# Values weighed in four 64x64 tiles, a new order of the steps, and x in runs of four pixels

## What was changed

Values of a chunk stand in v_tok without the zeros, and weigh_values handles a whole chunk at once: 64 matmuls of 64x64 weights with 33 columns in place of 32 of 128x64 with 66 columns, in four tiles; its output goes to two banks by window parity, and normalize_o follows that split, both its parts after all of weigh_values. In a turn, values(i+2) comes ahead of weigh_values(i), scores(i+1) ahead of the transposes of i, and move_o ahead of the second exponential. For chunks 3 to 7 x is loaded so that a partition receives four neighbouring pixels in one run of 1 KB (before: runs of 256 B), and is transposed by 16 matmuls with 64x64 tiles of the identity. ACT moves the values of a chunk in one activation in place of two. Statistics of x1 of late chunks and some waits are moved to other places. The core of the diff:

```diff
+    x_fours = x.rearrange("b r (g four) c -> b (r g) (four c)", four=4)
...
+    def long_pieces(sbuf, pair, row, batches=(0, 1)):
+
+        half = P // 2
+        spans = [(P * row - half, 0, P)] if row else [(P * ROWS - half, 0, half), (0, half, half)]
+        for b in batches:
+            for src, dst, n in spans:
+                yield x_fours[2 * pair + b, src:src + n], sbuf[dst:dst + n, b]
...
-        v_bd = [sb(f"v_bd{u}", [P, 2, WP, HEADS, 2, DS]) for u in range(V_BUFS)]
+
+        v_tok = [sb(f"v_tok{u}", [P, 2, WP, HEADS, DS]) for u in range(V_BUFS)]
...
+        def ot_bank(i):
+            return o1_bank if i != CHUNKS - 2 else qk_bank[:, 1]
...
+            def transpose_long(i):
+
+                pe.wait_ge(x_landed[i], transfers(loaded(i) % ROWS))
+                for px in range(4):
+                    for m in range(2):
+                        for half in range(2):
+                            b, rows = (m + half) % 2, slice(half * HALF, (half + 1) * HALF)
+                            by_column = x_bank(i)[b * C:(b + 1) * C, half].rearrange("c (g four) -> c four g", four=4)
+                            last = pe.matmul(by_column[:, px], by_fours(i)[rows, b, px * C:(px + 1) * C], ident[rows, rows],
+                                             start=True, stop=True)
+                last.then_inc(xt_done, 1)
...
-            def weigh_values(i, half):
+            def weigh_values(i):
+
                 if i == 0:
-                    pe.wait_ge(ones_set, 2 * V_BUFS)
+                    pe.wait_ge(ones_set, V_BUFS)
                 if i == 1:
-                    pe.wait_ge(v1_moved, 4)
+                    pe.wait_ge(v1_moved, 2)
                 else:
-                    pe.wait_ge(v_moved, 2 * (i if i else 1))
-                pe.wait_ge(exp_done, 2 * i + half + 1)
-                if i:
-                    pe.wait_ge(o_ready, 2 * i - 1)
-                by_window = o_bank[half][:, 0:NW * DS].rearrange("p (w2 b h d) -> p w2 b h d", w2=2, b=2, d=DS)
-                for h in range(HEADS):
+                    pe.wait_ge(v_moved, max(i, 1))
+                if i < CHUNKS - 1:
+                    pe.wait_ge(ot_moved, i) if i else pe.wait_ge(v1_moved, 2)
+                else:
+                    pe.wait_ge(o_ready, 2 * i)
+                for half in range(2):
+                    pe.wait_ge(exp_done, 2 * i + half + 1)
                     for b in range(2):
-                        for t2 in range(2):
-                            last = pe.matmul(by_window[t2 * Q:(t2 + 1) * Q, :, b, h],
-                                             probs_t[i % 2][:, half, t2 * HEADS + h, b * Q:(b + 1) * Q],
-                                             v_bd[i % V_BUFS][:, b, 2 * half + t2, h], start=True, stop=True)
+                        for h in range(HEADS):
+                            for m in range(2):
+                                for w2 in range(2):
+                                    t2, rows = (m + w2) % 2, slice(w2 * HALF, (w2 + 1) * HALF)
+                                    at = ((b * 2 + half) * HEADS + h) * DS
+                                    last = pe.matmul(o_bank[w2][t2 * Q:(t2 + 1) * Q, at:at + DS],
+                                                     probs_t[i % 2][rows, half, t2 * HEADS + h, b * Q:(b + 1) * Q],
+                                                     v_tok[i % V_BUFS][rows, b, 2 * half + t2, h], start=True, stop=True)
                 last.then_inc(pv_done, 1)
...
                 if 0 < i <= LATE:
                     pe.wait_ge(o_ready, 2 * i - 1)
                     transpose_x(CHUNKS - LATE + i - 1)
-                if i:
-                    transpose_scores(i, 0)
                 if i in (GN_X, GN_X1):
                     pe.wait_ge(o_ready, 2 * i - 1)
                     group_moments(*((0, 1) if i == GN_X else (1, 0)))
                 scores(i + 1)
+                if i:
+                    transpose_scores(i, 0)
+                    transpose_o(i - 1)
                 transpose_scores(i, 1)
                 if i:
-                    transpose_o(i - 1)
-                else:
-                    pe.wait_ge(v1_moved, 4)
+                    values(i + 2)
                 if 0 < i <= LATE:
                     pe.wait_ge(xt_moved, CHUNKS - LATE + i)
                 if i in (GN_X, GN_X1):
                     pe.wait_ge(gn_step, GN_STEPS * (2 if i == GN_X else 3))
-                weigh_values(i, 0)
-                if i < CHUNKS - 3:
+                weigh_values(i)
+                if i == 0:
                     values(i + 2)
-                if i:
+                else:
                     if i == 1:
                         pe.wait_ge(params_out, PARAMS_OUT)
                     project(i - 1)
-                weigh_values(i, 1)
-                if i == CHUNKS - 3:
-                    values(i + 2)
...
-                values = pt_bank if i == 0 else qk_bank if i == CHUNKS - 1 else s_bank
-                for w2 in range(2):
-                    half = slice(w2 * HALF, (w2 + 1) * HALF)
-                    act.activation(v_bd[i % V_BUFS][half].rearrange("p b t h w d -> p b (t h) w d")[:, :, :, w2, 0:D],
-                                   values[half, :, 0:HT].rearrange("p b (n d) -> p b n d", d=D),
-                                   ACT.Identity).then_inc(v_moved, 1)
+                values = pt_bank if i == 0 else s_bank
+                act.activation(v_tok[i % V_BUFS][:].rearrange("p b t h d -> p b (t h) d")[:, :, :, 0:D],
+                               values[:, :, 0:HT].rearrange("p b (n d) -> p b n d", d=D), ACT.Identity).then_inc(v_moved, 1)
...
                     exponentials(i, 0)
                 move_q(i + 2)
                 if i:
+                    if i <= LATE:
+                        move_x(CHUNKS - LATE + i - 1)
+                    move_k(i + 2, 0)
                     exponentials(i, 0)
-                if 0 < i <= LATE:
-                    move_x(CHUNKS - LATE + i - 1)
-                move_k(i + 2, 0)
-                exponentials(i, 1)
+                if i == 0:
+                    move_k(i + 2, 0)
                 if i:
                     move_o(i - 1)
+                exponentials(i, 1)
                 move_k(i + 2, 1)
                 move_values(i + 2)
...
-            def normalize_o(i, half):
-                dve.wait_ge(pv_done, 2 * i + half + 1)
-                o = o_bank[half][:, 0:NW * DS].rearrange("p (n h d) -> p n h d", h=HEADS, d=DS)
-                rec = rec_sum[i % 2][:, half].rearrange("p (n h) -> p n h", h=HEADS)
-                dve.reciprocal(rec, o[:, :, :, D]).then_inc(rec_ready, 1)
-                dve.wait_ge(rec_ready, 2 * i + half + 1)
-                dve.tensor_tensor(o_tok[i % 2][:, :, :, half].rearrange("p w2 b h d -> p (w2 b) h d"), o[:, :, :, 0:D],
-                                  rec.unsqueeze(3).to_broadcast([P, 4, HEADS, D]), ALU.mult).then_inc(o_ready, 1)
+            def normalize_o(i, w2):
+                if w2 == 0:
+                    dve.wait_ge(pv_done, i + 1)
+                o = o_bank[w2][:, 0:NW * DS].rearrange("p (n d) -> p n d", d=DS)
+                rec = rec_sum[i % 2][:, w2]
+                dve.reciprocal(rec, o[:, :, D]).then_inc(rec_ready, 1)
+                dve.wait_ge(rec_ready, 2 * i + w2 + 1)
+                dve.tensor_tensor(o_tok[i % 2][:, w2].rearrange("p b half h d -> p (b half h) d"), o[:, :, 0:D],
+                                  rec.unsqueeze(2).to_broadcast([P, NW, D]), ALU.mult).then_inc(o_ready, 1)
 
...
             for i in range(CHUNKS - 1):
                 if i:
+                    normalize_o(i - 1, 0)
                     normalize_o(i - 1, 1)
+                if i in (GN_X, GN_X1):
+                    group_variance(*((0, 1) if i == GN_X else (1, 0)))
                 if 2 <= i < CHUNKS - 2:
                     x1_statistics(i - 2)
-                if i in (GN_X, GN_X1):
-                    group_variance(*((0, 1) if i == GN_X else (1, 0)))
+                if i == CHUNKS - 2:
+                    add_residual(i - 2)
                 add_bias(i + 1, 0)
+                if i == CHUNKS - 2:
+                    find_max(i + 1, 0)
                 add_bias(i + 1, 1)
-                find_max(i + 1, 0)
+                if i < CHUNKS - 2:
+                    find_max(i + 1, 0)
                 find_max(i + 1, 1)
-                normalize_o(i, 0)
-                if i == CHUNKS - 2:
-                    normalize_o(i, 1)
-                if i:
+                if 0 < i < CHUNKS - 3:
                     if i == 1:
                         dve.wait_ge(params_out, PARAMS_OUT)
                     add_residual(i - 1)
...
             i = CHUNKS - 1
             dve.wait_ge(params_row, PARAMS_ROW)
             dve.wait_ge(mask_made, 1)
+            normalize_o(i - 1, 0)
+            normalize_o(i - 1, 1)
+            add_residual(i - 2)
             move_f(0)
-            x1_statistics(i - 3)
             normalize_o(i, 0)
```

(110 more changed lines are left out.)

7 lines of the change are left out of this document (removed).

## The computation

```python
def _gn(v, G=32, eps=1e-5):        # groups of 2 channels, over all pixels of a batch
    g = v.reshape(B_, H_, W_, G, C_ // G)
    m, s = jnp.mean(g, axis=(1, 2, 4), keepdims=True), jnp.var(g, axis=(1, 2, 4), keepdims=True)
    return ((g - m) / jnp.sqrt(s + eps)).reshape(v.shape)
# step 1: attention in shifted 8x8 windows, 2 heads of 32
x  = jnp.roll(_gn(x), (-4, -4), axis=(1, 2)), cut into windows of 64 pixels
q, k, v = xw @ W_qkv + b_qkv
sim = q @ k.T * 32 ** -0.5 + rel_pos[:, ri, rj]; sim = where(mask, -inf, sim)
out = softmax(sim) @ v @ W_out + b_out              # windows put back, rolled by (4, 4)
x1 = x + out
# step 2: attention along each row
f, g, h = _gn(x1) @ Wf + bf, _gn(x1) @ Wg + bg, _gn(x1) @ Wh + bh
y = x1 + sigmoid(f @ g.T) @ h
```

## Where the time went without the edit

| what | value |
|---|---|
| time, median of 3 runs | 171.37 us (170.36 to 172.46) |
| the profiled execution's own time | 171.57 us |
| span in its trace | 169.8 us |
| PE busy | 157.1 us (93%) |
| DVE busy | 134.5 us (79%) |
| ACT busy | 113.1 us (67%) |
| POOL busy | 90.6 us (53%) |
| granted PE clock | 1.00 throughout |
| HBM read, written | 4.52 MB, 4.19 MB |

### One profiled run, no edit

The page is one execution under the profiler, slowest core; times in us unless marked ns, Lnnn a source line. Parts: engine busy times, 40 slices in busy tenths (PEclk is TensorE's granted clock), DMA queues, the critical chain, the costliest instruction groups (busy, mean ns, idle before and its releaser), DMA issues.

```text
span 169.8 us, 8333 instructions
## 1 busy us (share of the span) xinstructions
PE 157.1 (93%) x3632; PEld 120.2 (71%) x3632; DVE 134.5 (79%) x306; ACT 113.1 (67%) x195; POOL 90.6 (53%) x171
## 2 busy tenths in 40 slices
PE   4877899999999999999999999999999999999990
PEld 4856686777678677777767776787668687877680
DVE  0457898999999797797779899799899877776751
ACT  2443889798778779779777867865844654646350
POOL 8999825843856964674485478557131653130000
PEclk9999999999999999999999999999999999999999
DMA  6996960000000000000000000000004344434434
GB/s 132 217 178 137 232 152 13 13 13 0 4 4 0 4 4 4 4 0 4 4 6 0 4 4 0 4 4 0 4 19 111 77 106 99 109 84 113 108 89 124
DMA packets 35765, 9.26 MB, mean 55 GB/s; under 512 B 35696, under 2 KB 35696, under 8 KB 35728
## 3 DMA queue, kind: packets, MB, share of 16 engines
q1 hardware_dynamic: 32768, 7.94, 21.6%
q10 hardware_dynamic: 2640, 0.66, 2.0%
q0 software_dynamic: 320, 0.12, 0.4%
HBM read 4.52 MB, written 4.19 MB: 51 GB/s over the span
## 4 chain that ended last, share of the span: by engine, by line
PE 66%; DVE 14%; SPq 5%; POOL 4%; ACT 4%; issue 3%; DMA 2%; POOLq 0%
PE s_bank L528 9%; PE pt_bank L561 8%; PE o_bank L579 8%; PE qk_bank L505 7%; SPq L297 5%; PE pt_bank L726 5%; PE o_bank L668 5%; PE pt_bank L713 4%; PE qk_bank L684 4%; PE s_bank L698 4%; PE s_bank L548 3%; PE pt_bank L606 3%; PE o_bank L590 3%; DVE scores_s L963 2%; DMA x_in<-in_x_dram 2%
## 5 line engine op out<-in xcount | busy, mean ns | idle before, releaser
L438 POOL TENSOR_TENSOR scores_s<-scores_s,row_max 128x512 f32<-128x512 f32 x32 | 32.8, 1045 | 33.9 <-DVE row_max L968 33.9
L963 DVE TENSOR_TENSOR scores_s<-s_bank,score_bias 128x512 f32<-128x512 f32 x32 | 20.7, 686 | 9.5 <-PE s_bank L528 9.3
L866 ACT ACTIVATE g_bd<-o_bank,bias_fg 32x256 f32<-32x256 f32 x30 | 14.0, 467 | 17.5 <-DVE f_bd L1000 17.1
L820 ACT ACTIVATE probs_t<-pt_bank 128x512 f32<-128x512 f32 x32 | 19.0, 596 | 7.9 <-PE pt_bank L561 7.9
L579 PEld LDWEIGHTS o_bank<-v_bd,probs_t 128*64 128x64 f32 x512 | 17.6, 137 | 8.4 <-issue 7.7
L805 ACT ACTIVATE k_bd<-qk_bank,bias_k_bd,head_mask 128x512 f32<-128x512 f32 x30 | 23.4, 784 | 0.0
L431 POOL TENSOR_SCALAR x1n<-image,rstd,shift 128x512 f32<-128x512 f32 x16 | 12.3, 772 | 19.2 <-PE qk_bank L684 19.1
L579 PE MATMUL o_bank<-v_bd,probs_t 128*64 128x66 f32 x512 | 22.1, 228 | 0.2 <-ACT o_t L825 0.2
L561 PE MATMUL pt_bank<-ident,scores_s 128*128 128x128 f32 x128 | 20.5, 285 | 0.6 <-POOL scores_s L438 0.6
L968 DVE TENSOR_REDUCE row_max<-scores_s 128x8 f32<-128x512 f32 x32 | 20.4, 676 | 0.0
L561 PEld LDWEIGHTS pt_bank<-ident,scores_s 128*128 128x128 f32 x128 | 13.6, 141 | 8.1 <-POOL scores_s L438 5.1
(11 more groups left out here) (122 smaller groups left out, 297.1 us busy)
## 6 DMA issues: line engine op xcount, KB each, us to landing
out_dram<-y_out SPq DMA_DIRECT2D x27, 128.0 KB, 2.4
x_in<-in_x_dram SPq DMA_DIRECT2D x24, 128.0 KB, 3.3
x_in<-in_x_dram ACTq DMA_DIRECT2D x4, 128.0 KB, 4.4
x_in<-in_x_dram SPq DMA_DIRECT2D x8, 64.0 KB, 2.6
out_dram<-y_out SPq DMA_DIRECT2D x8, 64.0 KB, 1.7
out_dram<-y_out ACTq DMA_DIRECT2D x1, 128.0 KB, 2.4
rel_run<-in_L_conv_rel_pos_dram POOLq DMA_DIRECT2D x4, 28.2 KB, 5.5
bias_qkv<-in_L_conv_b_qkv_dram POOLq DMA_DIRECT2D x6, 0.2 KB, 2.6
```

What stands on the lines that cost most here:

```text
L438: pool.tensor_tensor(p, p, row_max[i % 2][:, half].unsqueeze(2).to_broadcast([P, NW, Q]), ALU.subtract).then_inc(s_shifted, 1)
L820: act.activation(probs_t[i % 2][:, half].rearrange("p t q -> p (t q)"), pt_bank[:, half], ACT.Exp).then_inc(exp_done, 1)
L866: act.activation(g_bd[i % 2][f_rows], rows[g_rows], ACT.Identity, bias=bias_fg[g_rows, :]).then_inc(g_moved, 1)
L963: dve.tensor_tensor(scores_s[i % 2][:, half].rearrange("p (t2 w) k -> p t2 (w k)", t2=2), s_bank[:, half].rearrange("p (t2 x) -> p t2 x", ...
```

## Expected

The prediction took PE to bound the second stage, at about 5.96 us a turn, with the new order closing a loop. Its terms: 171.4 + 3 - 5 = 169.4; it predicted 169.0 us, range 163.5 to 173.5.

## Measured

New time over old: 1.052, so slower.

The changed kernel takes 179.94 us (median of 4, 179.29 to 180.96) against 170.99 us of the kernel before on the same chip; the ratio is 1.052, with a 95% interval of 1.047 to 1.057. It is slower by 9 us. Its span in the trace is 179.2 us, against 169.8.

What follows compares the result with a forecast made beforehand.

Steps and rivals of the forecast that it cites:

- a loop of PE and DVE closes, 6.1 to 6.3 us a turn: Second stage: bias, values, weighing, projection, residual, division, statistics and next bias wait in a circle, 6.1 to 6.3 us against 5.96.
- Twelve turns lose about 3 us: Second stage: the closed loop, at 6.1 to 6.3 us a turn against 5.96, costs about 3 us over twelve turns.
- one pass of statistics in each turn: Second stage, in the loop between the division and the next bias: one statistics pass of 0.69 us.
- The weighing at about 0.8 us: Second stage, in the loop between values and projection: weighing a chunk in the new form takes about 0.8 us.
- the 1.37 assumed: Second stage, in the loop: both parts of the score bias take 1.37 us before they release the values.
- the 5.5 that the forecast named for that case: Second stage, if the loop does not close: turns of 5.5 us, kernel 161 to 163 us; no separate chance given.
- About 2 us from the long runs of x: Loads of pair one: five of eight chunks in 1 KB runs end the statistics about 2 us earlier.
- 0.6 us from moving the values of a chunk in one instruction of ACT, in the first stage: First chain: one values move less gains 0.6 us.
- 0.6 us from the variance ahead of the statistics pass at the change of pair: Change of pair: putting the variance ahead of the statistics pass gains 0.6 us.
- 1.5 to 2 us at the hand-over and in the third stage: Hand-over to the third stage: late statistics moved out of its way gain 1.5 to 2 us.

## Afterwards

### Why the prediction missed

The forecast was 169.0 us (its terms add up to 169.4), in a range of 163.5 to 173.5, with 0.13 for slower by over 2%; measured were 179.94 us, 5.2% slower.

**The main cause** is the new order of the steps, not the new form of the weighing. In each turn PE now weighs a whole chunk (1.09 us) before it projects, DVE waits for the projection to add the residual, and only behind that residual come the division, a pass of statistics and the score bias, which PE's next values wait for. With the projection put ahead of the weighing and nothing else changed the kernel took 175.94 us, 4.0 us less, and a steady turn fell from 6.12 to 5.77 us. With the passes over x put behind the division it took 177.44 us, 2.5 us less. With these two and the last statistics of x1 back in place it took 171.08 us, the time of the kernel before. With the old form of the weighing kept in the new order it took 184.35 us; so the small tiles, with the single move of the values and the fewer clears that come with them, save 4.4 us there. What they would save in the old order was not run.

**That a loop of PE and DVE closes, 6.1 to 6.3 us a turn: right.** The forecast had the steps bias, values, weighing, projection, residual, division, statistics and next bias, and the chain of waits has these steps in this order, in 6.12 us. Moving the weighing out of the loop opened it.

**"Twelve turns lose about 3 us": this step failed.** Turns 1 to 12 took 80.62 us against 73.48, so they lost 7.1. The steady turn was multiplied by twelve, but only seven turns are of that kind, and they lost 0.8 us in all (six of 6.12 us for 5.96, and one of 6.20 for 6.34). The other five lost 6.3. In turns 1 and 2 DVE takes passes over x as well (0.69 us each), and since both parts of the division now stand behind the residual and these passes, PE waits 3.7 us for them before it can transpose the next chunk: 7.81 and 8.31 us, before 6.39 and 6.40. In turn 3 one pass over x (0.60 us of the chain) stands in the loop itself: 6.73 us, before 5.96. The turns with the group moments of the second and of the third stage take 7.32 and 7.53 us, before 6.31 and 6.32, by the same wait for the division (2.8 us). What the forecast had as one pass of statistics in each turn should have been counted turn by turn.

**The weighing at about 0.8 us: too small.** It takes 1.09 us, 17 ns a matmul, inside the stated span of 11 to 19 ns but near its upper end. The loop still came out at the lower end of its forecast: on the chain the weighing has 0.91 us (the rest overlaps the values), and the bias 1.20 us for the 1.37 assumed and the statistics 0.60 for 0.69. Once the loop was opened a turn took 5.77 us, not the 5.5 that the forecast named for that case.

**About 2 us from the long runs of x: it did not reach the end.** In the changed kernel the statistics of pair one end at 14.14 us in place of 14.94, with 192 GB/s moved in the first 8 us in place of 173. With the long runs and the transposes that go with them put alone into the kernel before they end at 13.19 us, 1.75 us sooner, and still that kernel took 171.01 us against 171.27: the load of the biases, landing at 15.60 us, left 1.1 us of the gain, and a new halt of PE of 1.38 us among its matmuls took back most of that. What the halt is stays open.

**0.6 us from moving the values of a chunk in one instruction of ACT, in the first stage: not seen.** The third queries_keys starts at 26.34 us, before 26.18; the halt of PE stands in the same stretch, so the two are not told apart.

**0.6 us from the variance ahead of the statistics pass at the change of pair: not seen.** The two turns with group moments got longer by 1.0 and 1.2 us, since their moments and their division stand behind the late residual.

**1.5 to 2 us at the hand-over and in the third stage: the sign was wrong.** From turn 13 to the first project_h the kernel lost 1.3 us, gained 0.6 in the next stretch, and lost 2.1 from the second project_h to the end. Taking the last statistics of x1 later spares DVE two passes at the hand-over, but the moments of pair two come two turns later, and PE waits 1.7 us for the first chunk normalized with them. With these statistics back in place, and the wait gone, the kernel took 178.86 us, 1.1 us less; by the medians of four runs that is a weak figure, though the trace shows the wait gone and 47.1 us in place of 49.05 from the second project_h to the end. The rest of the hand-over was not tried by itself.

### What to carry to other kernels

When steps of one engine are reordered, follow the loop from that engine through the others and back to itself, and count its length for each kind of turn; turns with extra work, such as statistics, are where it costs most. An engine that is busy 79% of the time, as DVE was before, can set the pace once one of its steps comes to depend on the end of another engine's turn. Between equal orders put first the step whose result another engine needs, here the projection ahead of the weighing.

### What the runs showed of the hardware

Half the columns gave little. A chunk was weighed by 32 matmuls of 128x64 weights and 66 columns in 1.24 us (38.8 ns each); 64 matmuls of 64x64 weights and 33 columns, spread over four tiles, took 1.09 us (17.0 ns each). The values step, 32 matmuls with such tiles and 64 columns, took 0.62 to 0.69 us, 19 to 22 ns each. So with 33 columns in place of 64 the spacing of matmuls in 64x64 tiles was only some 12 to 21% shorter. The Trainium skill, TensorEngine Tiling (Array Packing), section Instruction Overhead, says that a matmul carries some 60 cycles of overhead, and that one with a single column takes as long as one with 60. The traces agree so far that the duration of one was 220 ns with 33 columns and 224 with 64. They do not show that figure as a spacing, which was 17 ns with four tiles; 60 cycles at 2.4 GHz would be 25 ns, an estimate from that page's figure.

A change of tile shape seems to cost something. The same eight projection matmuls took 0.50 us on the chain behind a weighing in 64x64 tiles, and 0.64 us behind one with 128x64 weights. The weight loads of the weighing stood idle 7.7 us for "issue" (in 29 places) before the change and 1.0 us (in 3) after it. The same page of the Trainium skill, section Key Properties, says that a switch of tiling mode drains the engine; both numbers agree with that, though no run measured a switch by itself.

After PE's wait of 1.7 us in the third stage the granted clock fell to 0.57 for some 3 us in the changed kernel, and to 0.56 with the projection first; with the passes over x behind the division there was the same wait of 1.7 us and the clock stayed at 1.00. So the wait alone did not decide it. Of the four runs of the changed kernel two had a mean granted clock of 0.986 and took 180.96 and 180.27 us, the other two 0.998 and 0.997, with 179.29 and 179.60; by these runs such a stretch goes with about 1 us, and a loss of over 8 us stands without it.
